# Mixture-of-experts stage: ten tiles of halves placed among the experts' own tiles

## The edit

Ten tiles of halves (`SHARED`) are moved out of the loop into the unrolled part, one behind every third expert up to the thirtieth. They always run, whether or not all their halves have pairs. The loop takes only halves beyond the first twenty, again in groups of four tiles, at most 12 passes. The weights of halves have two buffers in place of four, with tensors of their own. In the unrolled part a buffer is refilled when its tile is done; in the loop the load is one tile ahead. The last tile's weights are loaded for a tile that may not run, as before with four tiles.

```diff
+SHARED, APART = 10, 3
+STEADY = BASE + SHARED
 ...
-MOST_GROUPS = -(-MOST_HALVES // (2 * GROUP))
-PLAN = BASE + (MOST_GROUPS + 1) * GROUP
+MOST_GROUPS = -(-(MOST_HALVES - 2 * SHARED) // (2 * GROUP))
+PLAN = STEADY + (MOST_GROUPS + 1) * GROUP
-WEIGHT_SLOTS = 3
+WEIGHT_SLOTS, REST_SLOTS = 3, 2
+ORDER = []
+for expert in range(EXPERTS):
+    ORDER += [expert * OWN + n for n in range(OWN)]
+    if expert % APART == APART - 1:
+        ORDER.append(BASE + expert // APART)
 ...
-        rest_up = sb("rest_up", [P, U, 2, DC * 2 * INTER])
-        rest_down = g.ctx_t[LOW][:].bitcast(F32)...
+        rest_up = sb("rest_up", [P, REST_SLOTS, 2, DC * 2 * INTER])
+        rest_down = sb("rest_down", [IW, REST_SLOTS, 2, IC * D])
 ...
-            for t in range(BASE):
+            for t in range(STEADY):
                 body(Step(t, t % U, t // U, U))
             with eng.Fori(0, MOST_GROUPS) as i:
-                has_pairs = eng.value_load(g.half_used[0:1, bass.ds(i * (2 * U), 1)], ...)
+                has_pairs = eng.value_load(g.half_used[0:1, bass.ds(i * (2 * U) + 2 * SHARED, 1)], ...)
                 with eng.If(has_pairs):
 ...
                 def load(s):
+                    if not isinstance(s.tile, int):
+                        hold(sp, g, y_done, s.tile)
+                        load_halves(s.at(1))
+                        return
                     hold(sp, g, y_done, s.tile + 1)
                     e = own(s)
                     if e is None:
-                        load_halves(s.at(U))
-                    elif s.tile % OWN == OWN - 1:
-                        if e + WEIGHT_SLOTS < EXPERTS:
-                            load_expert(sp, g, e + WEIGHT_SLOTS)
-                        if e >= EXPERTS - 2 * U and e % 2 == 0:
-                            t = BASE + (e - (EXPERTS - 2 * U)) // 2
-                            load_halves(Step(t, t % U, t // U, U))
+                        if shared(s)[0] + REST_SLOTS <= SHARED:
+                            load_halves(step_of(shared(s)[0] + REST_SLOTS))
+                    elif column(s) % OWN == OWN - 1 and e + WEIGHT_SLOTS < EXPERTS:
+                        load_expert(sp, g, e + WEIGHT_SLOTS)
+
+                for no in range(REST_SLOTS):
+                    load_halves(step_of(no))
```

More of the change, by code:

```diff
@@ L1474, in _ @@
                 link(v.tensor_copy(g.half_used[:], used[:]))
-                link(v.tensor_reduce(n_groups[:], used[:].rearrange("p (g t) -> p t g", t=2 * GROUP)[:, 0, :], AX.X, ALU.add))
+                link(v.tensor_reduce(n_groups[:], used[:, 2 * SHARED:].rearrange("p (g t) -> p t g", t=2 * GROUP)[:, 0, 0:MOST_GROUPS], AX.X, ALU.add))
                 link(v.tensor_copy(g.n_groups[:], n_groups[:]))
@@ L1553, in stage_experts @@
         y = sb("y", [P, U, D])
-        rest_up = sb("rest_up", [P, U, 2, DC * 2 * INTER])
-        rest_down = g.ctx_t[LOW][:].bitcast(F32).rearrange("p e c d -> p (e c d)").rearrange("p (u h n) -> p u h n", u=U, h=2)
-        rest_in = [sem(f"rest_in{u}") for u in range(U)]
+        rest_up = sb("rest_up", [P, REST_SLOTS, 2, DC * 2 * INTER])
+        rest_down = sb("rest_down", [IW, REST_SLOTS, 2, IC * D])
+        rest_in = [sem(f"rest_in{b}") for b in range(REST_SLOTS)]
         ps_x, ps_h, ps_gu, ps_y = bank("ps_x", 2), bank("ps_h", 2), bank("ps_gu", 2), bank("ps_y", 2)
@@ L1565, in steps, with stores_of, column, shared @@
         def steps(eng, body):
-            for t in range(BASE):
+            for t in range(STEADY):
                 body(Step(t, t % U, t // U, U))
             with eng.Fori(0, MOST_GROUPS) as i:
-                tile, lap = i * U + BASE, i + BASE // U
-                has_pairs = eng.value_load(g.half_used[0:1, bass.ds(i * (2 * U), 1)], min_val=0, max_val=1)
+                has_pairs = eng.value_load(g.half_used[0:1, bass.ds(i * (2 * U) + 2 * SHARED, 1)], min_val=0, max_val=1)
                 with eng.If(has_pairs):
-                    for u in range(U):
-                        body(Step(tile + u, u, lap, U))
+                    for u in range(STEADY, STEADY + U):
+                        body(Step(i * U + u, u % U, i + u // U, U))
         def groups_run(eng):
-            return eng.value_load(g.n_groups[0:1, 0:1], min_val=0, max_val=MOST_GROUPS) + BASE // U
-        def own(s):
-            return s.tile // OWN if isinstance(s.tile, int) and s.tile < BASE else None
+            return eng.value_load(g.n_groups[0:1, 0:1], min_val=0, max_val=MOST_GROUPS)
+        def stores_of(u, groups):
+            return groups + len(range(u, STEADY, U))
+        def column(s):
+            return ORDER[s.tile] if isinstance(s.tile, int) and s.tile < STEADY else s.tile
+        def own(s):
+            c = column(s)
+            return c // OWN if isinstance(c, int) and c < BASE else None
+        def shared(s):
+            c = column(s)
+            if isinstance(c, int):
+                return c - BASE, (c - BASE) % REST_SLOTS, (c - BASE) // REST_SLOTS + 1
+            laps = s.lap - BASE // U
+            return c - BASE, s.buf % REST_SLOTS, laps * (U // REST_SLOTS) + (s.buf // REST_SLOTS + 1)
         with nc.Block() as block:
@@ L1587, in load_halves, with step_of @@
                 def load_halves(s):
+                    no, b, _ = shared(s)
                     for half in range(2):
-                        expert = sp.value_load(g.half_expert[0:1, bass.ds((s.tile - BASE) * 2 + half, 1)], min_val=0, max_val=EXPERTS - 1)
+                        expert = sp.value_load(g.half_expert[0:1, bass.ds(no * 2 + half, 1)], min_val=0, max_val=EXPERTS - 1)
                         e = bass.ds(expert, 1)
[L1592 to L1595, removed]
+                        sp.dma_start(rest_up[:, b, half, :].rearrange("p (c f) -> p c f", c=DC),
+                                     g.up_dram[e, :, :].rearrange("a (c p) f -> p (a c) f", p=P)).then_inc(rest_in[b], 16)
+                        sp.dma_start(rest_down[0:IW, b, half, :].rearrange("p (c n) -> p c n", c=IC),
+                                     g.down_dram[e, :, :].rearrange("a (c p) n -> p (a c) n", p=IW)).then_inc(rest_in[b], 16)
+                def step_of(no):
+                    t = ORDER.index(BASE + no) if no < SHARED else BASE + no
+                    return Step(t, t % U, t // U, U)
                 def load(s):
+                    if not isinstance(s.tile, int):
+                        hold(sp, g, y_done, s.tile)
+                        load_halves(s.at(1))
+                        return
                     hold(sp, g, y_done, s.tile + 1)
@@ L1600, in load @@
                     if e is None:
-                        load_halves(s.at(U))
-                    elif s.tile % OWN == OWN - 1:
-                        if e + WEIGHT_SLOTS < EXPERTS:
-                            load_expert(sp, g, e + WEIGHT_SLOTS)
-                        if e >= EXPERTS - 2 * U and e % 2 == 0:
-                            t = BASE + (e - (EXPERTS - 2 * U)) // 2
-                            load_halves(Step(t, t % U, t // U, U))
+                        if shared(s)[0] + REST_SLOTS <= SHARED:
[4 more added lines that the diff above has]
+                    load_halves(step_of(no))
                 steps(sp, load)
                 groups = groups_run(sp)
-                for u in range(U):
-                    hold(sp, g, rest_in[u], (groups - (BASE // U - 1)) * 64)
+                for b in range(REST_SLOTS):
+                    hold(sp, g, rest_in[b], groups * (64 * U // REST_SLOTS) + 64 * len(range(b, SHARED + 1, REST_SLOTS)))
             @block.gpsimd
@@ L1619, in gather @@
                         hold(pool, g, x_turned, s.tile - (U - 1))
-                    nc.gpsimd.tensor_copy(index[:, s.buf:s.buf + 1], g.pair_token[:, bass.ds(s.tile, 1)]).then_inc(index_set, 1)
+                    nc.gpsimd.tensor_copy(index[:, s.buf:s.buf + 1], g.pair_token[:, bass.ds(column(s), 1)]).then_inc(index_set, 1)
                     hold(pool, g, index_set, s.tile + 1)
@@ L1629, in store @@
                         hold(pool, g, stored[s.buf], s.lap * 16)
-                    nc.gpsimd.tensor_copy(out_index[:, s.buf:s.buf + 1], g.pair_row[:, bass.ds(s.tile, 1)]).then_inc(out_index_set, 1)
+                    nc.gpsimd.tensor_copy(out_index[:, s.buf:s.buf + 1], g.pair_row[:, bass.ds(column(s), 1)]).then_inc(out_index_set, 1)
                     hold(pool, g, out_index_set, s.tile + 1)
@@ L1647, in _ @@
                 for u in range(U):
-                    hold(pool, g, stored[u], groups * 16)
-                    hold(pool, g, rows_in[u], groups * 16 + 16)
+                    hold(pool, g, stored[u], stores_of(u, groups) * 16)
+                    hold(pool, g, rows_in[u], stores_of(u, groups) * 16 + 16)
             @block.scalar
@@ L1699, in scale @@
                     hold(dve, g, y_done, s.tile + 1)
-                    v.tensor_scalar(y[:, s.buf, :], ps_y[:, s.buf % 2, :], g.pair_weight[:, bass.ds(s.tile, 1)], None,
```

(6 more changed lines are left out.)

## The computation

```python
x = _layernorm(x + _L0_attn_ref(x, Wq, Wk, Wv))          # causal attention, 16 heads of 16
x = _layernorm(x + _L0_xattn_ref(x, token_ids, ctx...))  # 4 hashed FFNs
x = _layernorm(x + _L0_ffn_ref(x, gate, gate_up_proj, down_proj))

def _L0_ffn_ref(hidden_states, gate, gate_up_proj, down_proj):
    router_logits = jnp.einsum('TD,DE->TE', x, gate)               # 32 experts
    routing_weights = jax.nn.softmax(router_logits, axis=-1)
    top_k_weights, top_k_indices = jax.lax.top_k(routing_weights, 4)
    top_k_weights = top_k_weights / top_k_weights.sum(axis=-1, keepdims=True)
    ...
    gate_up = jnp.einsum('TD,EDF->TEF', x, gate_up_proj)           # 512 -> 2 * 192
    g, u = jnp.split(gate_up, 2, axis=-1)
    next_states = jnp.einsum('TEF,EFD->TED', u * jax.nn.silu(g), down_proj)
    next_states = (next_states * router_weights[..., None]).sum(axis=1)
```

## The kernel as it stood

| | before |
|---|---|
| median of 3 runs | 1074.86 us (1074.12 to 1083.75) |
| the profiled execution's own time | 1086.7 us |
| its span | 1085.0 us |
| own tiles, first and last up product | 547.8 to 867.8 us |
| tiles of halves, first and last up product | 870.6 to 984.5 us |
| tiles whose rows were scaled and stored | 76 |
| loads of a half's up weights (768 KB each) | 32 |
| first load of the finish stage | 1013.58 us |
| PE busy | 870.2 us (80%) |

### One profiled run, no edit

How to read it: one execution, slowest core, us unless ns; L and a number is a source line. 1 busy time by engine, 2 the same in 40 slices (tenths; PEclk the granted TensorE clock), 3 DMA queues, 4 the chain that set the end, 5 groups by cost and what they waited for, 6 DMA issues and landing times. The chain is left out here.

```text
span 1085.0 us, 16136 instructions
## 1 busy us (share of the span) xinstructions
PE 870.2 (80%) x4488; PEld 528.1 (49%) x4489; DVE 453.9 (42%) x1253; ACT 326.3 (30%) x644; POOL 403.7 (37%) x640
## 2 busy tenths in 40 slices
PE   5899999999579999935889999999999996672000
PEld 4555555555258888724645555555555532221000
DVE  4446676754225666669812222222222220110376
ACT  2235555543423333313522222222222221110022
POOL 5100131311324444314534444444544442211397
PEclk9769999965779999967989999999999998886555
DMA  6955667430212121153046777677779989999795
GB/s 204 249 155 134 169 144 198 116 103 2 78 49 70 59 68 67 40 211 95 1 118 216 223 233 225 215 232 236 218 243 316 286 287 285 275 274 257 250 347 210
DMA packets 98048, 194.10 MB, mean 179 GB/s; under 512 B 8976, under 2 KB 45600, under 8 KB 97984
## 3 DMA queue, kind: packets, MB, share of 16 engines
q1 hardware_dynamic: 79168, 136.93, 44.9%
q0 software_dynamic: 15520, 50.87, 14.0%
q10 hardware_dynamic: 3296, 5.51, 1.5%
HBM read 147.27 MB, written 46.79 MB: 179 GB/s over the span
## 5 line engine op out<-in xcount | busy, mean ns | idle before, releaser
L1728 PE MATMUL experts_ps_gu<-up_w,experts_x_t 128*128 128x384 f32 x512 | 178.0, 492 | 4.1 <-issue 3.4
L1633 POOL DMA_INDIRECT y_rows<-experts_y,experts_out_index x76 | 75.6, 995 | 234.1 <-DVE experts_y L1700 229.2
L962 DVE CUSTOM_DVE_ANT_0 attn_unmasked<-attn_ps_s,attn_later_key 128x512 bf16<-128x512 f32 (+3 forms) x256 | 118.0, 488 | 88.9 <-PE attn_ps_s L1136 88.5
L1694 DVE TENSOR_TENSOR experts_h<-experts_ps_gu,experts_silu 128x192 f32<-128x192 f32 x77 | 27.5, 357 | 253.7 <-ACT experts_silu L1665 253.7
L1728 PEld LDWEIGHTS experts_ps_gu<-up_w,experts_x_t 128*128 128x128 f32 x512 | 93.4, 192 | 56.9 <-issue 7.0
L1728 PE MATMUL experts_ps_y<-down_w,experts_h_t 96*128 96x512 f32 x256 | 120.5, 593 | 0.0
L899 ACT ACTIVATE attn_exps<-attn_ps_t 128x1024 f32<-128x1024 f32 (+3 forms) x128 | 88.9, 701 | 74.8 <-PE attn_ps_t L1159 73.6
L1136 PE MATMUL attn_ps_s<-attn_ks,attn_qs 48*128 48x512 f32 (+3 forms) x256 | 97.6, 449 | 7.5 <-DVE attn_maxima L962 6.1
L1700 DVE TENSOR_SCALAR experts_y<-experts_ps_y,pair_weight 128x512 f32<-128x512 f32 x76 | 57.0, 751 | 109.4 <-PE experts_ps_y L1728 87.9
L1665 ACT ACTIVATE experts_silu<-experts_ps_gu 128x192 f32<-128x192 f32 x77 | 25.4, 330 | 224.2 <-PE experts_ps_gu L1728 147.6
L1622 POOL DMA_INDIRECT experts_rows<-x_rows,experts_index x80 | 79.8, 997 | 27.8 <-POOL experts_index L1620 27.8
(11 more groups left out here) (263 smaller groups left out, 1465.9 us busy)
## 6 DMA issues: line engine op xcount, KB each, us to landing
up_w<-_L_ffn_gate_up_proj_dram SPq DMA_DIRECT2D x32, 768.0 KB, 5.8
experts_rest_up<-_L_ffn_gate_up_proj_dram SPq DMA_DIRECT2D x32, 768.0 KB, 14.8
finish_ys<-y_rows SPq DMA_DIRECT2D x16, 1024.0 KB, 8.0
down_w<-in_L_ffn_down_proj_dram SPq DMA_DIRECT2D x32, 384.0 KB, 6.9
ctx_low<-in_L_ffn_down_proj_dram SPq DMA_DIRECT2D x32, 384.0 KB, 16.9
stack_rows<-attn_split SPq DMA_DIRECT2D x30, 256.0 KB, 3.5
attn_qs<-stack_rows SPq DMA_DIRECT2D x32, 192.0 KB, 4.5
attn_ks<-stack_rows SPq DMA_DIRECT2D x32, 192.0 KB, 5.4
```

What stands on the lines that cost most here:

```text
L962: last = v.tensor_tensor_reduce(out=unmasked[:, a, at:at + width], in0=ps_s[:, a, at:at + width], in1=later_key[:, T - width:T], scale=1.0 ...
L1633: nc.gpsimd.indirect_dma_start(out=g.y_rows, out_offset=bass.IndirectOffsetOnAxis(ap=out_index[:, s.buf:s.buf + 1], axis=0), in_=y[:, s.bu ...
L1728: last = pe.matmul(out, rows[:, c, :], own_w[:, e % WEIGHT_SLOTS, part], start=first, stop=final)
```

## A guess before measuring

TensorE bounds own tiles, weight loads the tiles of halves; up products end near 870.6 + 53 + 5 = 929 us, at most 16 us follow, the finish starts near 945, 68 us sooner: 1010 us predicted, range 1000 to 1044.

## On the chip

Run time went down by 5.9%.

The changed kernel took 0.9413 of the time before, with a 95% interval of 0.9331 to 0.9495: 5.9% faster. The ratio goes by the fast executions alone: two of the changed kernel's four, the profiled one of 1034.39 us among them, ran in the chip's slower state.

A forecast was written before the change was run, and what follows sets the result against it.

The forecast's parts named there:

- The likelier branch: Experts stage: 17 to 20 halves are used, so the loop runs no group; chance 0.7, time about 1010 us.
- A tile of halves among the experts at TensorE's price: Experts stage: each of ten moved tiles costs only its TensorE time, 5.3 us, as DMA has room there.
- 5 us for stalls: Experts stage, unrolled tiles: allowance for TensorE stalls while loads of halves overlap own tiles, 5 us in all.
- The rival by which halves' loads starve the experts' own weights: SyncE queue: each expert starved by over 6 us, a loaded group follows, 1090 us; slower given 0.02 overall.
- The tail: End of experts stage: last store, 12 empty passes and landing take at most 16 us after up products end near 929 us.
- the last 24 us before the change as loads for four tiles that never run: End of experts stage before the change: 24 us behind the last store at 989.68 are such unused loads.
- 68 us were forecast for the stage: End of experts stage: the finish starts near 945 us instead of 1013.58, 68 us sooner, less a few for surprises.
- The case with a group in the loop: Loop, 21 to 24 halves: one group runs, three tiles wait some 11 us each, plus a wasted load; about 1042 us.

## Afterwards

### Why the prediction was right, and where its terms were off

**The main cause.** The kernel got faster, to 0.9413 of the time before, because the weight loads of the tiles of halves now run beside the experts' own tiles. There TensorE was the bound and the DMA engines had room (0.70 busy before, 0.86 to 0.90 after), while at the end of the stage, from the fifth such tile on, TensorE had waited for each tile's 2.4 MB of weights (30.6 us in nine waits, at a DMA share of 1.07 to 1.08), some 10.5 us a tile instead of 5.2. Twelve tiles at the end, with four buffers, gave an experts stage of 465.5 us, from its first up product to the first load of the finish stage; the same twelve spread among the experts gave 411.0 us. That is 54.5 of the 65.6 us by which the change shortened the stage (45.8 if a wait of 8.7 us is left out that only the first of these two kernels has, at its start). By the whole times of these two kernels, 1.0029 and 0.9447 of the time before, the place is worth as much. Two empty tiles less are the next 10.8 us of the stage.

**The likelier branch came true.** The prediction took 17 to 20 halves as likelier than 21 to 24, from nothing more than that twelve tiles ran before. No group of the loop ran after, so it was at most 20. No row of the profile had decided this; the 0.7 was a judgement on the data, and that the forecast of 1010 us could come true at all owes something to luck.

**A tile of halves among the experts at TensorE's price: right.** 5.3 us for each of ten, 53 in all, was forecast, with 5 us for stalls. The time from the first up product to the end of the tiles grew by 52.0 us, and no wait for weights was left. The stalls forecast didn't come: the loads of such a tile are issued two of them ahead, for instance at 603.12 for the product at 662.73, about 60 us before the need. How near the limit that is was shown by a kernel with one such tile behind each of the first ten experts: DMA share 1.07, waits ahead of the last five of the ten, 17.3 us for one of these steps instead of 15.5, the stage 8.4 us longer. The rival by which halves' loads starve the experts' own weights didn't show even there, as all those waits were for halves' weights. It does exist: before the change two such waits made 3.4 us, and with the loads for four tiles of halves queued at the stage's start the fourth expert waited 8.7 to 9.4 us.

**The tail: one piece put at nothing.** The prediction put the finish 16 us behind the last up product: "both 15 passes' remainder and landing fit between" SyncE's last load and the finish's first, "at most 16 us". It started 25.3 us behind. For the passes and the landing 16 us was nearly right, as 18.2 us lie between the last store's issue and the finish. What it left out are the 7.1 us from the last up product to that issue, in which the last tile is still multiplied, scaled and stored. It also read the last 24 us before the change as loads for four tiles that never run. With twelve tiles at the end and loads for only one such tile the time from the last store to the finish was still 18.5 us instead of 23.9, so these loads account for about 5 us of it, and empty passes and the landing for the rest. With the loop cut to one pass that time fell from 18.2 to 7.7 us, so an empty pass costs at least 0.95 us. The Trainium skill, Advanced Engine Details and Errata, Control Flow Timing, gives about 108 ns for a compare-and-branch; this measurement is of the whole pass, which also loads a flag, and no run here takes the two apart. The stall allowance that wasn't needed made up for half of the 9 us that the tail was short, which is luck: 68 us were forecast for the stage and 65.6 measured, or 63.0 with the 2.6 us that the change adds ahead of the first up product.

**The case with a group in the loop: priced wrong, and not met.** The prediction gave each tile that waits in the loop 11 us, the pitch that DMA's rate sets, and 1042 us for the kernel. With ten tiles last and two buffers, whose loads start as late as the code of the loop has them start, a tile took 20.1 us, the load and the compute one after the other. Three such tiles would add some 27 us to those 1042, an estimate from that pitch: then little of the gain would be left on inputs with 21 to 24 halves. The changed loop itself wasn't run.

**The total.** 1010 us was forecast. The ratio of 0.9413 times the 1074.86 us that the forecast began from is 1011.8 us, and the two executions that the ratio goes by took 1008.51 and 1021.17 us. The median of all four, 1023.91 us, lies 14 us above the forecast, within the range of 1000 to 1044. The experts stage accounts for few of these 14 us, as it ended 63.0 us sooner after its first gather against the 65 that 1010 us stands for; the stages ahead of it, which the change leaves all but as they were, began it 9.9 us later in the profiled execution, and move by more than that from one execution to the next.

### What to carry to other kernels

Where one stage holds a stretch that TensorE bounds and one that weight loads bound, mix their tiles before speeding either up: add the bytes of one period of the mixed order, divide by its compute time, and compare with the rate that a full DMA stretch of the same trace shows (here 271 GB/s by the sum; 301 GB/s was seen full beside own tiles, 273 to 276 at the end of the stage). The Trainium skill says for such overlap, in DMA: Bandwidth & Descriptors, Rules for kernel authors, to issue early, compute, and wait late; the run with two buffers at the end, 20.1 us a tile, shows what it costs where there is nothing to compute in between. Count buffers from the instruction that frees one to the instruction that needs its refill, in the order in which the engine runs them: with the next up product ahead of this down product, two buffers overlap nothing.

### What the runs showed of the hardware

- A pass of a loop in which nothing runs, on all engines, took at least 0.95 us (eleven passes less: 10.5 us) and at most 1.4 us (16.3 us with twelve passes in them).
- Loads in the SyncE queue delay later ones even where their data is needed long after: the weights of eight halves, queued ahead of the stage, held the fourth expert's weights up so that TensorE waited 9.39 us; with the loads of two tiles in that place, as in the changed kernel, it waited for none.
- A stretch of full DMA, at shares of 1.04 to 1.08, moved 264 to 316 GB/s of weights and rows mixed, the least among tiles of halves at the end of the stage and the most where tiles of halves lay densest among own tiles. The Trainium skill, DMA: Bandwidth & Descriptors, Specifications, gives a fabric ceiling of 435 GB/s; nothing in this mix came near it, and for the budget of a period the rate of the own trace is the one to take.
- As TensorE idled for part of each tile at the end of the stage, its granted clock was 0.80 to 0.84 there and 0.66 with two buffers, against 1.00 where it was busy throughout.
